# GpSimd's sums of ScalarE's products over 1024 columns made as two sums of 512, one for each unit of eight examples

## The chip, the cores and the metric

The kernel runs on one core of one Trainium2 chip. The metric is the device time of one execution in microseconds (us). Engines are called by the short names of the profile: PE is TensorE's matmul part and PEld its weight load, DVE is VectorE, ACT is ScalarE, POOL is GpSimd, SP is SyncE.

## The reference

A recommendation tower in fp32: 1024 examples, 39 fields each with an embedding of 16 numbers, three cross layers, then a small MLP.

```python
def _L0_rec_ref(inputs, f0, f1, f2):          # inputs: examples x 39 fields x 16
    x0 = inputs
    xk = inputs
    outs = []
    for W in filters:                          # f0, f1, f2
        ...
        z = jnp.einsum('bfd,bgd->bfgd', x0, xk).reshape(b, f * g, d)
        cur = jnp.einsum('bpd,pm->bmd', z, W)  # 128 maps
        outs.append(cur)
        xk = cur
    result = jnp.concatenate(outs, axis=1)
    return jnp.sum(result, axis=-1)
...
z = _L0_rec_ref(e, L0_rec_f0, L0_rec_f1, L0_rec_f2)
h = jnp.concatenate([z, dense_ctx], axis=1)
h = jnp.maximum(h @ W_top1 + b_top1, 0.0)
h = jnp.maximum(h @ W_top2 + b_top2, 0.0)
y = h @ W_top3
```

The second cross layer is the costly one: for each example and each of its 16 dimensions, x2 = sum over 39 fields f of x0[f] * (x1 @ W2[f]).

## The kernel before, in words

The 1024 examples are 32 chunks of 32 examples (`g` = 0 to 31); four chunks are a tile of 128 examples. A chunk is four units of 8 examples, and 8 examples by 16 dimensions are the 128 partitions of a unit. A chunk has 20 slots `u`. Slots 0 to 9 work on units 0 and 1 (the first half), slots 10 to 19 on units 2 and 3. A half of a chunk has the number `q`. Slot u of a half is field group `k` = u mod 10, four fields wide (three in group 9). Every engine runs one program written out slot by slot, and semaphores alone tie the engines together.

- **PE** (`layer2`, L479) makes for each slot and each of its two units (i = 0, 1) one PSUM bank: three matmuls of 512 columns, x1 times the weights of four fields. There are six banks in a ring (`ps_ring`), so bank number n + 6 can be started only when bank n has been read. PE's program also holds the first cross layer of the next chunk (L455, L450), the four matmuls that make the third layer's products of the chunk before (`gram`, L488) and the MLP of the tile before (L499, L515, L524).
- Who empties a bank depends on the group. **ACT** takes groups 0, 2, 5 and 7 (`ON_ACT`): it multiplies each field's 128 columns by x0 (L669, four operations for a bank), writes group 0 to `prod` and the others to `later`, a buffer of two places (`LATER`). **DVE** takes groups 1, 3, 4, 6, 8 and 9: it multiplies and adds into `acc` in one operation for each field and unit (L833; L830 for the first field), in turn for unit 0 and unit 1, so unit 0 of a group is done with the seventh of its eight operations.
- **POOL** adds up what ACT wrote (`fold`): after groups 2, 5 and 7 it adds `later` to `prod` (L409, both units in one operation of 1024 columns). It waits for ACT's second bank. After group 7 it halves the sum twice (L413, L417) and after group 9 it adds DVE's `acc` to it (L425), which gives `x2t`, the input of L488. ACT may overwrite a place of `later` when the sum two before has been made (`s_fold`). POOL's program also holds the gathers of the embedding rows four chunks ahead (L389, ten for a chunk, on even slots ahead of the sum of that slot; twenty in chunk 0).
- Between its groups **DVE** has the products for the first layer of the chunk after next: `pairs` = `pairs` * `same` (L785, 117 partitions by 512, both inputs in SBUF), seven for a chunk, at the end of slots 6, 8, 10, 12, 14, 16 and 18; in slots 2 to 24 counted from the start there are fourteen, closer together. Two splits (L810, L791) and a reduction (L796) follow. Chunks 30 and 31 have no L785.

Of the kernel before, what the change touches and what calls it, by code (L numbers as in the profile page):

```python
# [40 lines left out]
TSLOTS = CHUNKS * SLOTS  # L41
ON_ACT = (0, 2, 5, 7)
NA = len(ON_ACT)
RING = 6
SPLIT = (2, 5)
SPLIT_FROM = 2
# [86 lines left out]
def act_banks(q, k):  # L133

    return 2 * (NA * q + ON_ACT.index(k) + 1)

# [14 lines left out]
def build(nc, t_ids, t_first, t_table, t_ctx, t_wu, t_wl, t_w1, t_w2, t_top1, t_b1, t_top2, t_b2, t_top3,  # L151
          t_ident, t_mask, x0_dram, xt_dram, t_out):
    with ExitStack() as ctx:
# [133 lines left out]

        def folded(v):

            return (NA + 1) * (v // (NA - 1)) + v % (NA - 1) + 1  # L290

        def pair_of(n, i):

# [89 lines left out]
        def _(pool):  # L383
# [16 lines left out]
            def fold(q, k):  # L400
                g, h = q // 2, q % 2
                part = prod[:, q % 2, :, :]
                at = (NA + 1) * q
                for a in range(1, NA):
                    if k == ON_ACT[a]:
                        pool.wait_ge(s_prod, act_banks(q, k))
                        if a > 1:
                            pool.wait_ge(s_fold, at + a - 1)
                        nc.gpsimd.tensor_tensor(part, part, later[:, later_at(q, a), :, :], ALU.add  # L409
                                                ).then_inc(s_fold, 1)  # L410
                if k == ON_ACT[-1]:
                    pool.wait_ge(s_fold, at + NA - 1)
                    nc.gpsimd.tensor_tensor(part[:, :, 0:2 * P], part[:, :, 0:2 * P],  # L413
                                            part[:, :, 2 * P:4 * P], ALU.add
                                            ).then_inc(s_fold, 1)
                    pool.wait_ge(s_fold, at + NA)
                    nc.gpsimd.tensor_tensor(part[:, :, 0:P], part[:, :, 0:P],  # L417
                                            part[:, :, P:2 * P], ALU.add
                                            ).then_inc(s_fold, 1)
                if k == GROUPS - 1:  # L420
                    pool.wait_ge(s_fold, at + NA + 1)
                    pool.wait_ge(s_acc, dve_ops(q, k))
                    if h == 0:
                        wait(pool, s_gram_ps, UNITS * (g - 1))
                    nc.gpsimd.tensor_tensor(x2t[:, g % 2, 2 * h:2 * h + 2, :], part[:, :, 0:P],  # L425
                                            acc[:, q % 2, :, :], ALU.add).then_inc(s_x2t, 1)
# [507 lines left out]
```

## Time and profile before

| | |
|---|---|
| median of 3 runs | 1311.54 us (1309.66 to 1312.22) |
| the profiled execution, its own time | 1310.29 us |
| its span in the trace | 1308.5 us |
| PE busy | 1263.3 us (97%) |
| DVE busy | 1076.8 us (82%) |
| POOL busy | 994.9 us (76%) |
| ACT busy | 789.0 us (60%) |
| granted clock of PE, mean over the span | 0.999 of full speed |

The span is the time from the first to the last instruction of the program; the execution took 1.8 us more. Busy time of PE is modelled, and neighbouring matmuls overlap in it, so that 97% does not mean that nothing could be saved there; a bank that comes late shows as idle time in front of a matmul.

### The profile page before, as it was taken

The numbers are of one execution on the slowest core, as the hardware profiler recorded it, in microseconds if no ns is written. First come the engines' busy times: TensorE is split into PE (matmuls) and PEld (weight loads), VectorE is DVE, ScalarE is ACT, GpSimd is POOL, SyncE is SP. The second block draws the span as 40 slices with busy tenths as digits, with TensorE's granted clock in tenths as the row PEclk, the third lists the DMA queues.
The fourth block names the chain that finished last, engine by engine and source line by source line (L and its number), as shares of the span: only waits on it lengthen the run. The fifth ranks groups of instructions, "written<-read, shape, count | busy, mean of one in ns | idle before, by whom it ended". The sixth has DMA issues, their size and how long they took to land.

```text
span 1308.5 us, 20227 instructions
## 1 busy us (share of the span) xinstructions
PE 1263.3 (97%) x5676; PEld 981.4 (75%) x5676; DVE 1076.8 (82%) x3310; ACT 789.0 (60%) x2634; POOL 994.9 (76%) x708
## 2 busy tenths in 40 slices
PE   2898999999999999999999999999999999999998
PEld 2566777877778777887778877788777877778777
DVE  3799998789986898878997899878998789986883
ACT  1456666466655666556665566655666466655672
POOL 6889888768886788858886788867888768853563
PEclk9999999999999999999999999999999999999999
DMA  5443332123222332223222242222223133222000
GB/s 180 104 107 87 95 96 63 54 50 69 63 55 58 46 72 62 61 48 65 60 63 56 48 71 63 64 46 56 63 64 69 48 51 68 62 55 56 2 1 1
DMA packets 182087, 81.95 MB, mean 63 GB/s; under 512 B 139740, under 2 KB 151005, under 8 KB 181975
## 3 DMA queue, kind: packets, MB, share of 16 engines
q1 hardware_dynamic: 103518, 70.80, 21.5%
q10 hardware_dynamic: 68216, 7.29, 3.9%
q0 software_dynamic: 10240, 2.58, 2.5%
q8 instruction: 45, 0.74, 0.2%
q14 instruction: 68, 0.55, 0.1%
HBM read 74.12 MB, written 6.49 MB: 62 GB/s over the span
## 4 chain that ended last, share of the span: by engine, by line
PE 83%; DVE 11%; issue 3%; DMA 2%; POOL 1%; ACT 0%; SPq 0%; ACTq 0%; POOLq 0%; DVEq 0%
PE ps_ring L479 57%; PE ps_l L455 10%; DVE acc L833 8%; PE ps_mlp L499 5%; PE ps_ring L488 4%; PE ps_l L450 3%; PE ps_mlp L515 2%; PE ps_mlp L524 1%; DVE pairs L785 1%; DMA pairs<-x_dram 1%; DVE x1l L791 1%; POOL emb L389 1%; DVE sum_next L796 1%; PE ps_mlp L564 1%; DMA x_dram<-emb 0%
## 5 line engine op out<-in xcount | busy, mean ns | idle before, releaser
L833 DVE SCALAR_TENSOR_TENSOR acc<-ps_ring,x0t,acc 128x128 f32<-128x128 f32 x2816 | 768.6, 341 | 143.9 <-PE ps_ring L479 143.3
L409 POOL TENSOR_TENSOR prod<-prod,later 128x1024 f32<-128x1024 f32 x192 | 460.6, 2399 | 214.5 <-ACT later L669 212.8
L479 PE MATMUL ps_ring<-wh,x1h 128*128 128x512 f32 (+1 forms) x1280 | 588.2, 460 | 15.4 <-DVE acc L833 13.4
L669 ACT ACTIVATE later<-ps_ring,x0t 128x128 f32<-128x128 f32 x1536 | 418.5, 384 | 303.0 <-PE ps_ring L479 282.9
L479 PE MATMUL ps_ring<-wl,x1h 128*128 128x512 f32 (+1 forms) x1280 | 499.6, 390 | 0.0
L479 PE MATMUL ps_ring<-wh,x1l 128*128 128x512 f32 (+1 forms) x1280 | 497.6, 389 | 0.0
L389 POOL DMA_INDIRECT emb<-in_table,rows_of x320 | 334.3, 1045 | 66.9 <-issue 38.1
L479 PEld LDWEIGHTS ps_ring<-wh,x1h 128*128 128x128 f32 x1280 | 241.3, 188 | 107.0 <-issue 29.5
L479 PEld LDWEIGHTS ps_ring<-wl,x1h 128*128 128x128 f32 x1280 | 241.8, 189 | 70.7 <-issue 27.1
L479 PEld LDWEIGHTS ps_ring<-wh,x1l 128*128 128x128 f32 x1280 | 240.7, 188 | 52.4
L785 DVE TENSOR_TENSOR pairs<-pairs,same 117x512 f32<-117x512 f32 x224 | 216.7, 970 | 14.5 <-DMA pairs<-x_dram 14.5
L669 ACT ACTIVATE prod<-ps_ring,x0t 128x128 f32<-128x128 f32 x512 | 139.5, 383 | 132.5 <-PE ps_ring L479 132.5
L455 PE MATMUL ps_l<-pairs,ws 117*128 117x512 f32 x328 | 167.7, 594 | 0.7 <-DVE pairs L785 0.5
L679 ACT ACTIVATE diag<-x0t,mask 128x160 f32<-128x160 f32 x256 | 126.2, 635 | 3.1 <-ACT y L725 3.1
L413 POOL TENSOR_TENSOR prod<-prod 128x512 f32<-128x512 f32 x64 | 100.4, 1569 | 5.0
L488 PE MATMUL ps_ring<-diag,x2t 128*128 128x320 f32 x256 | 89.6, 432 | 1.2 <-POOL x2t L425 1.2
L499 PEld LDWEIGHTS ps_mlp<-gram,w 128*128 128x128 f32 x546 | 74.9, 191 | 16.0 <-issue 10.1
L830 DVE TENSOR_SCALAR acc<-ps_ring,x0t 128x128 f32<-128x128 f32 x128 | 44.0, 346 | 39.4 <-PE ps_ring L479 39.0
L455 PEld LDWEIGHTS ps_l<-pairs,ws 117*128 117x128 f32 x328 | 62.2, 190 | 18.1 <-DVE pairs L785 3.3
L499 PE MATMUL ps_mlp<-gram,w 128*128 128x128 f32 x546 | 75.5, 274 | 0.0
L691 ACT COPY gram<-ps_ring 128x320 f32<-128x320 f32 x128 | 59.3, 463 | 17.7 <-PE ps_ring L488 14.6
L488 PEld LDWEIGHTS ps_ring<-diag,x2t 128*128 128x128 f32 x256 | 48.0, 188 | 18.3 <-issue 6.9
(56 smaller groups left out, 552.9 us busy)
## 6 DMA issues: line engine op xcount, KB each, us to landing
pairs<-x_dram SPq DMA_DIRECT2D x221, 234.0 KB
same<-x_dram SPq DMA_DIRECT2D x32, 234.0 KB
emb<-in_table,rows_of POOLq DMA_INDIRECT x320
xt_dram<-spread ACTq DMA_DIRECT2D x32, 80.0 KB
x0t<-xt_dram SPq DMA_DIRECT2D x32, 80.0 KB, 3.2
gram<-in_w SPq DMA_DIRECT2D x3, 832.0 KB, 7.8
w<-in_w SPq DMA_DIRECT2D x13, 192.0 KB
x_dram<-emb ACTq DMA_DIRECT2D x32, 72.0 KB, 2.7
```

What stands on the lines that cost most here:

```text
L389: pool.indirect_dma_start(emb[0:m, n % AHEAD, k, :], None, t_table, bass.IndirectOffsetOnAxis(ap=rows_of[0:m, n, k:k + 1].bitcast(U32), ax ...
L409: nc.gpsimd.tensor_tensor(part, part, later[:, later_at(q, a), :, :], ALU.add).then_inc(s_fold, 1)
L413: nc.gpsimd.tensor_tensor(part[:, :, 0:2 * P], part[:, :, 0:2 * P], part[:, :, 2 * P:4 * P], ALU.add).then_inc(s_fold, 1)
L455: nc.tensor.matmul(ps_l1[:, :], ws[:, i, :], pairs[:, i, :], start=first, stop=last).then_inc(s_l1, 1)
L479: mm = nc.tensor.matmul(out, x[:, g % 2, P * s:P * s + P], w[:, cols], start=(m == 0), stop=(m == 2))
L488: nc.tensor.matmul(ring("gram", g, s)[:, 0:FC * UB], x2t[:, g % 2, s, :], diag[:, g % 2, s, :, :].rearrange("p f b -> p (f b)"), start=Tru ...
L499: mm = nc.tensor.matmul(ps_mlp[:, 0:P], w2[:, f, :], gram[:, column(f), :], start=(f == 0), stop=(f == FIELDS - 1))
L669: ins = nc.scalar.mul(to[:, i, P * n:P * n + P], ring("y", j, i)[:, P * n:P * n + P], x0t[:, g % 3, f % 4, 2 * h + i, f // 4:f // 4 + 1])
L679: ins = nc.scalar.mul(diag[:, g % 2, :, :, b].rearrange("p s (j k) -> p j s k", j=4), x0t[:, g % 3, :, :, :], mask[:, b:b + 1])
L691: nc.scalar.copy(gram[:, :, at:at + UB], ring("gram", g, s)[:, 0:FC * UB].rearrange("p (f b) -> p f b", b=UB)).then_inc(s_gram, 1)
L785: nc.vector.tensor_tensor(pairs[:, i, :], pairs[:, i, :], same[:, n % 2, :], ALU.mult).then_inc(s_z1, 1)
L833: nc.vector.scalar_tensor_tensor(to, src, x0, to, ALU.mult, ALU.add).then_inc(s_acc, 1)
```

## The change

Each sum of 1024 columns becomes two sums of 512 columns, the first for unit 0 and the second for unit 1. The first waits for ACT's first bank of the group, the second for its second bank. Each waits also for the sum of the same unit one group earlier. The sums are counted in `s_fold`, so a half has eight counts in place of five, and the numbers that others wait for (`folded`, the waits of L413, L417 and L425) are changed to match: ACT waits, as before, until both units of the sum two before are done.

```diff
+SUMS = 2 * (NA - 1) + 2
...
         def folded(v):
 
-            return (NA + 1) * (v // (NA - 1)) + v % (NA - 1) + 1
+            return SUMS * (v // (NA - 1)) + 2 * (v % (NA - 1)) + 2
...
-                at = (NA + 1) * q
+                at = SUMS * q
                 for a in range(1, NA):
                     if k == ON_ACT[a]:
-                        pool.wait_ge(s_prod, act_banks(q, k))
-                        if a > 1:
-                            pool.wait_ge(s_fold, at + a - 1)
-                        nc.gpsimd.tensor_tensor(part, part, later[:, later_at(q, a), :, :], ALU.add
-                                                ).then_inc(s_fold, 1)
+                        for i in range(2):
+                            pool.wait_ge(s_prod, act_banks(q, k) - 1 + i)
+                            if a > 1:
+                                pool.wait_ge(s_fold, at + 2 * (a - 2) + i + 1)
+                            nc.gpsimd.tensor_tensor(part[:, i, :], part[:, i, :],
+                                                    later[:, later_at(q, a), i, :], ALU.add
+                                                    ).then_inc(s_fold, 1)
                 if k == ON_ACT[-1]:
-                    pool.wait_ge(s_fold, at + NA - 1)
+                    pool.wait_ge(s_fold, at + SUMS - 2)
...
-                    pool.wait_ge(s_fold, at + NA)
+                    pool.wait_ge(s_fold, at + SUMS - 1)
...
                 if k == GROUPS - 1:
-                    pool.wait_ge(s_fold, at + NA + 1)
+                    pool.wait_ge(s_fold, at + SUMS)
```

POOL is the only engine whose instructions change. In the second half of a chunk of the steady state its program was, from the gathers of slot 10 to the sum that makes `x2t` (the semaphores that an instruction waits for stand in brackets):

```order
L389 DMA emb<-in_table,rows_of 128x16 x2
L409 TENSOR_TENSOR prod<-prod,later 128x1024 [waits s_prod]
L389 DMA emb<-in_table,rows_of 128x16
L409 TENSOR_TENSOR prod<-prod,later 128x1024 [waits s_fold,s_prod]
L389 DMA emb<-in_table,rows_of 128x16
L409 TENSOR_TENSOR prod<-prod,later 128x1024 [waits s_fold,s_prod]
L413 TENSOR_TENSOR prod<-prod 128x2x256 [waits s_fold]
L417 TENSOR_TENSOR prod<-prod 128x2x128 [waits s_fold]
L389 DMA emb<-in_table,rows_of 96x16
L425 TENSOR_TENSOR x2t<-prod,acc 128x256 [waits s_acc,s_fold]
```

The same place of the changed program, where the lines from the sums on are two or three higher:

```order
L390 DMA emb<-in_table,rows_of 128x16 x2
L411 TENSOR_TENSOR prod<-prod,later 128x512 [waits s_prod] x2
L390 DMA emb<-in_table,rows_of 128x16
L411 TENSOR_TENSOR prod<-prod,later 128x512 [waits s_fold,s_prod] x2
L390 DMA emb<-in_table,rows_of 128x16
L411 TENSOR_TENSOR prod<-prod,later 128x512 [waits s_fold,s_prod] x2
L416 TENSOR_TENSOR prod<-prod 128x2x256 [waits s_fold]
L420 TENSOR_TENSOR prod<-prod 128x2x128 [waits s_fold]
L390 DMA emb<-in_table,rows_of 96x16
L428 TENSOR_TENSOR x2t<-prod,acc 128x256 [waits s_acc,s_fold]
```

Nothing has moved past anything else: each sum stands twice, and the gathers and the later sums keep their places.

## Rows read from the trace of the kernel before

**Rows 1.** The page: the chain that ended last, by engine.

```profile
PE 83%; DVE 11%; issue 3%; DMA 2%; POOL 1%; ACT 0%; SPq 0%; ACTq 0%; POOLq 0%; DVEq 0%
```

**Rows 2.** Windows, chunks 1 and 3: length, busy us (x instructions) of each engine.

```profile
79.10:120.90 41.80, 36.54 (x145) 26.27 (x146) 41.80 (x112) 24.11 (x80) 38.69 (x28) 1.00 0.36 89
157.40:193.30 35.90, 35.62 (x146) 26.78 (x144) 33.00 (x105) 23.93 (x80) 31.23 (x23) 1.00 0.39 99
```

**Rows 3.** Waits, whole span: who waited for whom, us in total, times, longest.

```profile
POOL prod L409 <- ACT later L669: 212.8, 106, 5.8
...
ACT later L669 <- POOL prod L409: 19.1, 11, 3.2
...
PEld ps_ring L479 <- ACT gram L691: 7.6, 24, 0.3
```

**Rows 4.** Instructions on `prod`, whole span: durations in ns, min/median/max.

```profile
L409 POOL TENSOR_TENSOR prod<-prod,later x192: 2363/2399/2428, 48.1 to 1284.1; 128x1024 f32<-128x1024 f32 x192
L413 POOL TENSOR_TENSOR prod<-prod x64: 1266/1624/1642, 62.7 to 1286.5; 128x512 f32<-128x512 f32 x64
```

**Rows 5.** L785 on DVE, whole span: durations in ns, min/median/max.

```profile
L785 DVE TENSOR_TENSOR pairs<-pairs,same x224: 672/692/3240, 29.3 to 1218.5; 117x512 f32<-117x512 f32 x112
```

**Rows 6.** Timeline, chunk 14, first half: start, us, instruction, [idle before].

```profile
608.44 2.39 POOL L409 TENSOR_TENSOR prod<-prod,later 128x1024 f32<-128x1024 f32 x1
...
610.43 0.96 DVE L785 TENSOR_TENSOR pairs<-pairs,same 117x512 f32<-117x512 f32 x1
...
610.91 1.64 POOL L413 TENSOR_TENSOR prod<-prod 128x512 f32<-128x512 f32 x1
```

**Rows 7.** Timeline, chunk 14, second half, from group 5 on.

```profile
620.94 0.89 ACT L669 ACTIVATE later<-ps_ring,x0t 128x128 f32<-128x128 f32 x3 [1.67 <-PE ps_ring L479]
...
621.71 0.64 ACT L669 ACTIVATE later<-ps_ring,x0t 128x128 f32<-128x128 f32 x2
...
622.11 0.68 DVE L785 TENSOR_TENSOR pairs<-pairs,same 117x512 f32<-117x512 f32 x1
...
622.21 0.91 ACT L669 ACTIVATE later<-ps_ring,x0t 128x128 f32<-128x128 f32 x3
...
623.20 2.42 POOL L409 TENSOR_TENSOR prod<-prod,later 128x1024 f32<-128x1024 f32 x1 [1.77 <-ACT later L669]
...
625.76 0.96 POOL L389 DMA_INDIRECT emb<-in_table,rows_of  x1
...
625.85 0.50 PE L479 MATMUL ps_ring<-wh,x1h 128*128 128x512 f32 x1 [0.27 <-DVE acc L833]
...
625.97 0.68 DVE L785 TENSOR_TENSOR pairs<-pairs,same 117x512 f32<-117x512 f32 x1
```

**Rows 8.** Timeline, chunk 16, second half, from group 5 on.

```profile
693.55 1.14 ACT L669 ACTIVATE later<-ps_ring,x0t 128x128 f32<-128x128 f32 x4 [1.33 <-PE ps_ring L479]
...
695.13 0.68 DVE L785 TENSOR_TENSOR pairs<-pairs,same 117x512 f32<-117x512 f32 x1
...
696.93 2.15 DVE L833 SCALAR_TENSOR_TENSOR acc<-ps_ring,x0t,acc 128x128 f32<-128x128 f32 x8
...
699.50 0.39 PE L479 MATMUL ps_ring<-wh,x1h 128*128 128x512 f32 x1
```

**Rows 9.** Timeline, chunk 1.

```profile
82.96 0.95 POOL L389 DMA_INDIRECT emb<-in_table,rows_of  x1 [0.30 <-issue]
83.03 3.84 DVE L785 TENSOR_TENSOR pairs<-pairs,same 117x512 f32<-117x512 f32 x2
83.92 2.39 POOL L409 TENSOR_TENSOR prod<-prod,later 128x1024 f32<-128x1024 f32 x1
```

**Rows 10.** Timeline, the end of the last chunk.

```profile
1283.85 3.45 DVE L833 SCALAR_TENSOR_TENSOR acc<-ps_ring,x0t,acc 128x128 f32<-128x128 f32 x13 [0.35 <-PE ps_ring L479]
1284.06 2.37 POOL L409 TENSOR_TENSOR prod<-prod,later 128x1024 f32<-128x1024 f32 x1 [0.95 <-ACT later L669]
...
1289.42 0.81 PE L488 MATMUL ps_ring<-diag,x2t 128*128 128x320 f32 x2 [1.17 <-POOL x2t L425]
```

## The prediction

> **What bounds the kernel now.** I read the page first. The chain that ended last is 83% PE and 11% DVE, and POOL is 1% of it [rows 1]. So the path runs on PE, and leaves it only where a bank of the ring is emptied late. Then the windows, one for each chunk. Chunk 3 takes 35.90 us with PE busy for 35.62, chunk 1 takes 41.80 us with PE busy for 36.54 and DVE for all 41.80 [rows 2]. The reader should see two regimes: in the first two chunks DVE is the limit, later PE is. The chunks repeat in fours to a few hundredths of a us, so that what one group of rows shows for chunk 14 or 16 holds for each chunk of its kind.
>
> The waits say where the edited instruction matters. POOL's sums waited 212.8 us for ACT, and ACT waited 19.1 us for them, in 11 places [rows 3]. Nearly all of POOL's waiting is slack that costs nothing; it is what the change spends.
>
> What remains is the place where POOL and DVE meet. L785 takes 672 ns at best and 3240 ns at worst [rows 5], a spread that the accumulating operations of DVE do not have. The reason is in [rows 6]: L785 starts at 610.43, 0.40 us before the sum of 608.44 ends at 610.83, and takes 0.96 us, 0.28 more than alone. The halving sum behind it starts at 610.91, while L785 runs, and takes 1.64 us in place of 1.27. So a sum and L785 exclude each other, the later one stands still, and the delay is what is left of the earlier one. A sum that was never overtaken has 2363 to 2428 ns in all 192 cases [rows 4].
>
> **The change, part by part.** *Cost of the sums.* The trace has no contiguous sum of 512 columns. The nearest is the halving sum, also 512 columns, at 1266 ns when nothing stood in its way [rows 4]. Two of them are 2.53 us, and between dependent sums POOL leaves 0.08 us (608.44 + 2.39 to 610.91 [rows 6]). So a pair occupies 2.61 us against 2.40: 192 times 0.21 us are 40 us more of POOL. It lies in the 212.8 us of waiting for ACT. Lower bound: half of 2399, which is no added work at all; upper: 1.62 us each if L785 stands in front of every one, 160 us, still covered in the steady state but not in the first two chunks.
>
> *The waits.* No engine gets a new wait, and ACT waits for the same moment as before. The first sum can start one bank earlier. In [rows 7] ACT's eight operations start 0.26 us apart and last 0.38 (two of them 0.64, the row of 621.71). The fourth starts at 621.71, so the first bank ends at 622.09; the eighth ends at 623.12, and POOL follows 0.08 us later, at 623.20. So the first sum is to start at 622.17 and the pair to end at 624.8 in place of 625.6.
>
> *Where the earlier start lands.* DVE's L785 of slot 14 starts at 622.11 [rows 7]: until now 1.1 us ahead of the sum, now within 0.06 us of it. Behind it on DVE stand the split, the reduction and group 6, and PE waits for unit 0 of group 6: it idles until 625.85, released by DVE [rows 7]. This is the one place in the steady state where DVE holds PE. If the sum goes first, L785 ends 0.57 us behind it (610.83 to 611.39 [rows 6]): 622.17 + 1.27 + 0.57 = 624.01 in place of 622.79, 1.22 us late, and PE is late by the same. Some of it comes back, as PE also has short waits for ACT's copy of the third layer's products, up to 0.3 us each in 24 places [rows 3], one of them right behind this one, and a PE that comes later does not wait there. I take 0.17 off, about half of that: 1.05 us a chunk. It is so in the chunks of this kind and of the next, 2, 3, 6, 7 to 26, 27: 14 chunks, **+14.7 us**. If L785 goes first, this term is nothing. The order of the two is the unknown of this change. Rows for "POOL first": in [rows 9] two L785 take 3.84 us from 83.03 on; the first, if it took the usual 0.68, was over at 83.71, 0.21 us before the sum's start at 83.92, and yet the second ends at 86.87, behind the sum. So POOL can hold the resource before its recorded start. There the sum stood ready behind a gather; at 622.17 it would come out of a wait, and so have less of that lead. I put POOL first at 0.46, DVE first at 0.54, and the latter falls apart into three cases below, so that POOL first is the likeliest course.
>
> The Trainium skill, page "SBUF — State Buffer", section "SBUF: two separate sides", says that the port pair which the two engines share is an exclusive lock, held for the whole instruction by whichever starts first. By recorded starts that rule gives slot 14 to DVE, and this term would be zero; the rows of chunk 1 point the other way. Which of the two decides here is the first rival below.
>
> *Every fourth chunk (4, 8 to 28).* In chunk 16 the first bank of group 5 ends at 694.69 and L785 starts at 695.13 [rows 8]. The first sum runs from 694.77 to 696.04, surely ahead, and L785 ends at 696.61, 0.80 late. Group 6 takes 2.15 us for eight operations, and its unit 0 ends one operation, 0.26 us, ahead of the group: 699.08 - 0.26 = 698.82. PE needed it at 699.50 [rows 8]. With 0.08 us for the signal, as from ACT to POOL, that is 0.60 us of slack. Left: 0.2 us, 7 times, **+1.4 us**. In the chunks like 17 the same L785 comes a whole us ahead of ACT's first bank; they gain slack and nothing else.
>
> *First halves.* The pair of group 7 in chunk 14 ends near 610.3 in place of 610.83, so that the halving sum is now ahead of the L785 of 610.43 and delays it by 0.8 where it was 0.28. I reckon that PE has nearly that much slack there, as in [rows 8]; I take 0.1 us in 7 chunks, **+0.7 us**.
>
> *The first two chunks.* DVE is the limit there, and ten L785 stand behind sums for up to 2.5 us, as the one that ends at 86.87 [rows 9]. A sum of half the length blocks for at most 1.27 us. Chunk 1 is 5.9 us longer than chunk 3 [rows 2], which bounds the gain there; chunk 0 can add a little. Against it: POOL is nearly full there (38.69 of 41.80 us [rows 2]), a pair costs 0.21 us more and is cut into by L785, and ACT's waits for sums, up to 3.2 us [rows 3], grow. I take **-3 us**, between -8 and +2.
>
> *The end.* The last sum starts at 1284.06 and PE waits 1.17 us for `x2t` [rows 10]. The pair starts a bank earlier, at 1283.0, and ends at 1285.6 in place of 1286.4; the rest of POOL's chain moves with it. DVE's last operation ends at 1287.30, the halvings at 1287.8, so all of it counts: **-0.8 us**.
>
> **Sum.** 14.7 + 1.4 + 0.7 - 3 - 0.8 = +13.0 us on the profiled execution's 1310.29 us (1308.5 of span and 1.8 around it): 1323.3. That execution lies 1.25 us below the median shown, so the median is put at 1324.5; I say **1324**.
>
> **The rivals.** *DVE first, and nothing in its place (0.17).* L785 starts 0.06 us ahead by the rows, and DVE's instructions overlap their forerunners by 0.08 us, so it may hold the resource before POOL is awake. Then the sum waits until about 622.65, ends at 623.9, its second at 625.3, and the steady state stays as it is: 1.4 + 0.7 - 3 - 0.8, 1310 us, no measurable change.
>
> *The loss one slot later (0.13).* With DVE first in slot 14, the gather of slot 16 starts at 625.4 and not 625.76, and the sum of group 7 stands ready behind it from 625.5 on, just the case of [rows 9]. L785 of slot 16 starts at 625.97. If the waiting sum takes the resource, L785 ends at about 628.3 in place of 626.65; group 9 is 1.6 us late, and PE, if it has for its unit 0 the 0.60 us of slack of [rows 8], loses 1.0 us a chunk: 14.0 + 1.4 + 0.7 - 3.8 = 12.3, 1323 us, the same time from another place.
>
> *Faster (0.24).* The decisive point is again DVE's being first at both places, and then that the first two chunks give more than 3 us: each blocked L785 there is shorter by 1.1 us, and where chunk 1 is longer than PE's own work, PE was waiting on DVE. With -7 there, -0.8 at the end and nothing elsewhere: 1303 to 1306 us. Against it speaks POOL's full load there.
>
> *Everything collides (0.1).* POOL first in slot 14 and again in 16: DVE is 2.5 us late, PE 2.0 us in 14 chunks: up to 1338 us.
>
> **How the numbers follow.** POOL first in slot 14 alone, the forecast, has 0.36, the same with a second collision 0.1, the loss in slot 16 alone 0.13: together 0.59 for slower. DVE first with small gains and losses that cancel has 0.17, the faster case 0.24. About 0.2% of the time, 2.6 us, is what a measurement of this kernel tells from no change. So faster 0.24, same 0.17, slower 0.59. The range leaves out the worst collisions and the best of the first chunks: 1305 to 1331; the likeliest case alone has 1319 to 1328.
>
> **What the profile would show.** In chunk 14 the L785 of slot 14 at 1.9 us in place of 0.68, PE idle before the bank of slot 18 at 1.5 us in place of 0.27, chunks 3, 7 and so on about 37 us long in place of 35.9, chunks like 17 unchanged. The sums of 512 columns at 1.27 us where nothing blocks them. PE's last wait for `x2t` near 0.4 us. I am wrong if L785 of slots 14 and 16 keep their 0.68 us.

## The result

The changed kernel takes **1337.69 us** (median of 4 runs, 1336.31 to 1338.67); the kernel before took 1310.6 us on the same chip. The ratio is 1.0208, with a 95% interval of 1.0195 to 1.0221: 27 us slower. I had forecast 1324, between 1305 and 1331. The sign was right, the size was half of what came, and it came from another slot than I said.

The profiled execution has a span of 1334.5 us, 26.0 more than before. In the changed file the lines from the sums on are two or three higher: the sums are L411, the products L788 (before L785), DVE's accumulating operation L836, the halving sum L416, the matmul of a bank L482, ACT's multiplication L672, the gather L390.

The page of the changed kernel, busy time by engine and the chain that ended last:

```profile
PE 1270.4 (95%) x5676; PEld 978.8 (73%) x5676; DVE 1088.5 (82%) x3310; ACT 789.1 (59%) x2634; POOL 1046.3 (78%) x900
...
PE 74%; DVE 13%; issue 7%; POOL 5%; ACT 0%; DMA 0%; POOLq 0%; SPq 0%; ACTq 0%
```

POOL has 51 us more work than before, and the chain, 83% PE in [rows 1], is now 74% PE, with more DVE and POOL in it. The windows of chunks 1, 3 and 4 of the changed kernel (length, then busy us and count of PE, PEld, DVE, ACT and POOL, granted clock, DMA share, GB/s):

```profile
76.55:120.67 44.12, 38.39 (x144) 27.48 (x145) 41.95 (x104) 25.42 (x85) 40.61 (x36) 0.96 0.35 87
157.35:195.22 37.87, 36.22 (x145) 26.66 (x145) 35.03 (x105) 23.98 (x80) 32.77 (x29) 1.00 0.38 94
195.22:235.73 40.51, 39.11 (x175) 30.00 (x175) 35.85 (x111) 24.26 (x81) 34.78 (x30) 1.00 0.25 60
```

And chunks 3 and 4 of the kernel before, cut at the same events (the start of a chunk's first bank on PE):

```profile
157.35:193.30 35.95, 35.67 (x146) 26.83 (x145) 33.05 (x106) 23.93 (x80) 31.27 (x23) 1.00 0.39 99
193.30:231.88 38.58, 38.58 (x176) 30.16 (x175) 33.87 (x108) 24.23 (x81) 32.47 (x24) 1.00 0.28 64
```

Chunk 3 starts at 157.35 us in both kernels. Counted from the first bank, though, the first three chunks take 119.20 us in place of 118.43; the first bank is 0.75 us sooner, and the two cancel in these two executions. From there on chunk 3 is 1.92 us longer and chunk 4 1.93, at the same granted clock, and the pattern holds to the end. The periods from chunk to chunk, in us, worked out from the first banks in the timelines:

```
chunk     0      1      2      3      4      5      6      7      8
before  40.08  41.85  36.51  35.95  38.58  45.85  36.51  35.95  38.59
after   38.39  44.12  36.68  37.87  40.51  45.85  36.51  37.87  40.48
```

Every fourth chunk from 3 on and every fourth from 4 on, seven of each up to 27 and 28, is 1.92 us longer: 14 times 1.92 is 26.9 us. The end, from the first bank of the last chunk on, takes 52.43 us in place of 53.27, which is -0.84. Together 26.1 us, against 26.0 in the spans.

The waits of the changed kernel, whole span (who waited for whom, us in total, times, longest):

```profile
POOL prod L411 <- ACT later L672: 173.7, 99, 5.7
PEld ps_ring L482 <- DVE acc L836: 54.9, 51, 3.6
PE ps_ring L482 <- DVE acc L836: 28.7, 46, 3.2
ACT later L672 <- POOL prod L411: 10.7, 4, 4.4
```

And two rows of the same view of the kernel before:

```profile
PEld ps_ring L479 <- DVE acc L833: 21.8, 31, 3.5
PE ps_ring L479 <- DVE acc L833: 13.4, 19, 3.2
```

POOL's waiting for ACT shrank from 212.8 us [rows 3] to 173.7, so the added 43 us of sums were paid out of slack, as forecast. ACT waits for sums less than before. What grew is PE's waiting for DVE: 15.3 us more on the matmuls in 27 more places, about two for each of the 14 chunks, and 33.1 us more on the weight loads. Durations on `prod`, whole span, in ns, min/median/max, answering to [rows 4]:

```profile
L411 POOL TENSOR_TENSOR prod<-prod,later x384: 1264/1296/1777, 48.8 to 1311.1; 128x512 f32<-128x512 f32 x192
L416 POOL TENSOR_TENSOR prod<-prod x64: 1278/1614/1825, 63.4 to 1312.5; 128x512 f32<-128x512 f32 x64
```

The same view of the products, answering to [rows 5]:

```profile
L788 DVE TENSOR_TENSOR pairs<-pairs,same x224: 673/685/3464, 29.0 to 1245.3; 117x512 f32<-117x512 f32 x112
```

### Slots 14 to 16 of chunk 14

The timeline of the changed kernel, second half of chunk 14 from group 5 on and the start of chunk 15 (start, us, instruction, [idle before <- releaser]):

```profile
632.46 0.88 ACT L672 ACTIVATE later<-ps_ring,x0t 128x128 f32<-128x128 f32 x3 [1.67 <-PE ps_ring L482]
...
633.22 0.64 ACT L672 ACTIVATE later<-ps_ring,x0t 128x128 f32<-128x128 f32 x2
...
633.62 0.68 DVE L788 TENSOR_TENSOR pairs<-pairs,same 117x512 f32<-117x512 f32 x1
633.68 3.03 POOL L411 TENSOR_TENSOR prod<-prod,later 128x512 f32<-128x512 f32 x2 [0.55 <-ACT later L672]
...
635.80 2.18 ACT L672 ACTIVATE later<-ps_ring,x0t 128x128 f32<-128x128 f32 x8 [1.17 <-PE ps_ring L482]
...
636.86 0.96 POOL L390 DMA_INDIRECT emb<-in_table,rows_of  x1 [0.16 <-POOL prod L411]
...
637.49 3.45 DVE L788 TENSOR_TENSOR pairs<-pairs,same 117x512 f32<-117x512 f32 x1
...
637.84 2.54 POOL L411 TENSOR_TENSOR prod<-prod,later 128x512 f32<-128x512 f32 x2
...
640.46 1.61 POOL L416 TENSOR_TENSOR prod<-prod 128x512 f32<-128x512 f32 x1
...
640.86 2.15 DVE L836 SCALAR_TENSOR_TENSOR acc<-ps_ring,x0t,acc 128x128 f32<-128x128 f32 x8
...
642.81 0.50 PE L482 MATMUL ps_ring<-wh,x1h 128*128 128x512 f32 x1 [0.90 <-DVE acc L836]
...
644.96 0.50 PE L482 MATMUL ps_ring<-wh,x1h 128*128 128x512 f32 x1 [0.49 <-DVE acc L836]
```

These rows answer to [rows 7]. In **slot 14** L788 starts at 633.62 and the first sum at 633.68, 0.06 us apart as forecast. L788 keeps its 0.68 us; the two sums take 3.03 in place of 2.54, so it was the sum that stood still. That is so in all 14 chunks of these kinds.

In **slot 16** it is the other way round. ACT's first bank of group 7 is ready at 636.96 (the fourth of eight operations 0.26 us apart, from 635.80, 0.38 long). POOL is then in the gather, until 637.82. L788 has a recorded start of 637.49, 0.35 us ahead of the sum's 637.84, and yet ends at 640.94: both sums lie between. The second ends at 640.38, and L788 ends 0.56 us behind it, the distance that [rows 6] showed for a product behind a sum. L788 is 2.77 us late in every one of the 14 chunks. Group 8 on DVE starts at 640.86, and PE, which had only one idle stretch here before, of 0.27 us, gets two more, 0.90 and 0.49 us, both released by DVE.

What PE loses by them, worked out from the starts of the banks in the two timelines, counted from the start of chunk 14: bank 0 of slot 1 of chunk 15 comes 1.45 us later than before, bank 0 of slot 2 1.82 later, bank 1 of slot 2 1.92, and all that follow 1.92. Nothing of it is given back.

**Chunk 16**, answering to [rows 8]:

```profile
710.14 2.99 POOL L411 TENSOR_TENSOR prod<-prod,later 128x512 f32<-128x512 f32 x2 [0.72 <-ACT later L672]
...
710.50 1.48 DVE L788 TENSOR_TENSOR pairs<-pairs,same 117x512 f32<-117x512 f32 x1
...
714.07 0.48 PE L482 MATMUL ps_ring<-wh,x1h 128*128 128x512 f32 x1
```

L788 is 0.80 us late, to the hundredth as forecast, and the bank of 714.07 has no idle time ahead of it that DVE ended. In the first half of chunk 14, answering to [rows 6]:

```profile
619.88 2.54 POOL L411 TENSOR_TENSOR prod<-prod,later 128x512 f32<-128x512 f32 x2
...
621.95 1.03 DVE L788 TENSOR_TENSOR pairs<-pairs,same 117x512 f32<-117x512 f32 x1
...
622.50 1.64 POOL L416 TENSOR_TENSOR prod<-prod 128x512 f32<-128x512 f32 x1
```

The product is 0.35 us late, where it was 0.28, and not 0.8: it began 0.47 us before the pair ended, and got the turn between the pair and the halving sum.

**Chunk 1**, answering to [rows 9], and the **end**, answering to [rows 10]:

```profile
83.18 0.95 POOL L390 DMA_INDIRECT emb<-in_table,rows_of  x1 [0.30 <-issue]
...
83.73 3.53 DVE L813 TENSOR_TENSOR zl<-pairs,zh 117x512 fp32r<-117x512 f32 x1
...
84.14 2.57 POOL L411 TENSOR_TENSOR prod<-prod,later 128x512 f32<-128x512 f32 x2
...
1309.85 2.54 POOL L411 TENSOR_TENSOR prod<-prod,later 128x512 f32<-128x512 f32 x2 [0.82 <-ACT later L672]
...
1310.67 3.45 DVE L836 SCALAR_TENSOR_TENSOR acc<-ps_ring,x0t,acc 128x128 f32<-128x128 f32 x13 [0.35 <-PE ps_ring L482]
```

In chunk 1 it is DVE's split behind a gather that waits for a whole pair of halved sums: 3.53 us in place of 0.68. At the end the last pair starts 0.82 us before DVE's last group, where the sum of 1024 columns started 0.21 us behind it [rows 10]. PE's last wait for `x2t` fell from 1.17 us to 0.33 (its row says `0.33 <-POOL x2t L428`).

### The profile page after: what moved, and what is told of

Read it like the earlier page. It is cut to its first block, busy times and chain, and to the rows that moved or that the text cites. A ratio compares the mean times of both kernels' runs of the same rounds, so it can differ in the third digit from the quotient of the medians.

```text
span 1334.5 us, 20547 instructions
## 1 busy us (share of the span) xinstructions
PE 1270.4 (95%) x5676; PEld 978.8 (73%) x5676; DVE 1088.5 (82%) x3310; ACT 789.1 (59%) x2634; POOL 1046.3 (78%) x900
## 4 chain that ended last, share of the span: by engine, by line
PE 74%; DVE 13%; issue 7%; POOL 5%; ACT 0%; DMA 0%; POOLq 0%; SPq 0%; ACTq 0%
PE ps_ring L482 50%; DVE acc L836 11%; PE ps_l L458 8%; PE ps_mlp L502 5%; PE ps_ring L491 4%; POOL emb L390 3%; PE ps_l L453 3%; PE ps_mlp L518 2%; POOL prod L411 1%; PE ps_mlp L527 1%; DVE pairs L788 1%; DVE x1l L794 1%; PE ps_mlp L567 1%; DVE sum_next L799 1%; POOL prod L416 0%
## 5 line engine op out<-in xcount | busy, mean ns | idle before, releaser
L836 DVE SCALAR_TENSOR_TENSOR acc<-ps_ring,x0t,acc 128x128 f32<-128x128 f32 x2816 | 768.6, 342 | 152.1 <-PE ps_ring L482 151.8
L411 POOL TENSOR_TENSOR prod<-prod,later 128x512 f32<-128x512 f32 x384 | 503.8, 1335 | 175.5 <-ACT later L672 173.7
L482 PE MATMUL ps_ring<-wh,x1h 128*128 128x512 f32 (+1 forms) x1280 | 585.1, 457 | 34.9 <-DVE acc L836 28.7
L672 ACT ACTIVATE later<-ps_ring,x0t 128x128 f32<-128x128 f32 x1536 | 418.4, 384 | 330.0 <-PE ps_ring L482 319.0
L482 PE MATMUL ps_ring<-wl,x1h 128*128 128x512 f32 (+1 forms) x1280 | 499.5, 390 | 0.0
L482 PE MATMUL ps_ring<-wh,x1l 128*128 128x512 f32 (+1 forms) x1280 | 497.6, 389 | 0.0
L390 POOL DMA_INDIRECT emb<-in_table,rows_of x320 | 341.1, 1066 | 66.6 <-issue 37.4
L482 PEld LDWEIGHTS ps_ring<-wh,x1h 128*128 128x128 f32 x1280 | 241.2, 188 | 139.9 <-DVE acc L836 54.9
L482 PEld LDWEIGHTS ps_ring<-wl,x1h 128*128 128x128 f32 x1280 | 241.8, 189 | 66.6 <-issue 23.5
L482 PEld LDWEIGHTS ps_ring<-wh,x1l 128*128 128x128 f32 x1280 | 240.7, 188 | 52.5
L788 DVE TENSOR_TENSOR pairs<-pairs,same 117x512 f32<-117x512 f32 x224 | 225.7, 1010 | 13.7 <-DMA pairs<-x_dram 13.7
L672 ACT ACTIVATE prod<-ps_ring,x0t 128x128 f32<-128x128 f32 x512 | 139.6, 383 | 130.6 <-PE ps_ring L482 130.6
L416 POOL TENSOR_TENSOR prod<-prod 128x512 f32<-128x512 f32 x64 | 98.4, 1537 | 5.0
L428 POOL TENSOR_TENSOR x2t<-prod,acc 128x256 f32<-128x256 f32 x64 | 50.2, 784 | 16.6 <-DVE acc L836 13.9
```

Of the source, the lines that this page charges most:

```text
L390: pool.indirect_dma_start(emb[0:m, n % AHEAD, k, :], None, t_table, bass.IndirectOffsetOnAxis(ap=rows_of[0:m, n, k:k + 1].bitcast(U32), ax ...
L411: nc.gpsimd.tensor_tensor(part[:, i, :], part[:, i, :], later[:, later_at(q, a), i, :], ALU.add).then_inc(s_fold, 1)
L482: mm = nc.tensor.matmul(out, x[:, g % 2, P * s:P * s + P], w[:, cols], start=(m == 0), stop=(m == 2))
L672: ins = nc.scalar.mul(to[:, i, P * n:P * n + P], ring("y", j, i)[:, P * n:P * n + P], x0t[:, g % 3, f % 4, 2 * h + i, f // 4:f // 4 + 1])
L788: nc.vector.tensor_tensor(pairs[:, i, :], pairs[:, i, :], same[:, n % 2, :], ALU.mult).then_inc(s_z1, 1)
L836: nc.vector.scalar_tensor_tensor(to, src, x0, to, ALU.mult, ALU.add).then_inc(s_acc, 1)
```

## The experiments

Three theories stood after the result. **Slot 16**: the whole loss comes from there, where a sum that is ready behind a running gather gets ahead of a product that begins during the gather, and its second half follows at once. **Load**: it lies in the added instructions of POOL, their waits, their counting, or the products standing still wherever they do. **First chunks**: a good part comes from there. (The letters in the expectations are those of each text itself.) All times are device medians; the ratio is to the kernel before on the same chip.

| kernel | us (runs) | before | ratio, 95% interval |
|---|---|---|---|
| the change | 1337.69 (4) | 1310.6 | 1.0208 [1.0195, 1.0221] |
| e1, second half waits for the first | 1326.76 (4) | 1309.52 | 1.0132 [1.0115, 1.0149] |
| e2, group 7 whole | 1312.66 (10) | 1309.52 | 1.0015 [1.0005, 1.0024] |
| e3, only group 7 halved | 1308.92 (10) | 1309.52 | 0.9997 [0.9988, 1.0007] |
| e4, both halves wait for both banks | 1313.35 (10) | 1309.52 | 1.0026 [1.0017, 1.0036] |
| e5, e4 and e1 together | 1313.20 (10) | 1311.42 | 1.0021 [1.0012, 1.0031] |
| e6, a product moved, halves | 1327.70 (4) | 1311.42 | 1.0142 [1.0120, 1.0164] |
| e7, a product moved, whole sums | 1327.48 (4) | 1311.42 | 1.0148 [1.0117, 1.0179] |
| e8, gather behind the sums | 1314.88 (6) | 1311.42 | 1.0031 [1.0018, 1.0044] |
| e9, three places in `later` | 1336.13 (4) | 1309.68 | 1.0204 [1.0177, 1.0231] |
| e10, chunks 0 and 1 halved | 1313.07 (9) | 1309.68 | 1.0021 [1.0011, 1.0031] |
| e11, chunks 30 and 31 halved | 1309.18 (11) | 1309.68 | 0.9997 [0.9988, 1.0006] |
| e12, gather ahead of group 5 | 1321.04 (4) | 1309.68 | 1.0088 [1.0072, 1.0103] |

### e1: the second half waits for the first

```diff
-                            if a > 1:
-                                pool.wait_ge(s_fold, at + 2 * (a - 2) + i + 1)
+                            if a > 1 or i == 1:
+                                pool.wait_ge(s_fold, at + 2 * (a - 1) + i)
```

> The second sum of 512 columns also waits for the first to be complete. Theory A (the trace of the changed kernel: L788 of slot 16 stands still for 2.77 us in 14 chunks, because the first half of group 7's pair took the shared resource ahead of it and the second half, already ready, followed without letting DVE in): now DVE gets in between the halves, L788 of slot 16 is 1.4 to 1.6 us late in place of 2.77, PE loses about 1.0 us in place of 1.9 in each of the 14 chunks: about 1324 us. Theory B (the loss is POOL's added work, 40 us and more): one more wait on POOL makes it no faster than the changed kernel, 1337 us or above.

Slots 14 to 16 of chunk 14 in this kernel, timeline:

```profile
631.45 2.18 ACT L672 ACTIVATE later<-ps_ring,x0t 128x128 f32<-128x128 f32 x8 [1.17 <-PE ps_ring L482]
...
632.69 0.96 POOL L390 DMA_INDIRECT emb<-in_table,rows_of  x1
...
633.14 2.40 DVE L788 TENSOR_TENSOR pairs<-pairs,same 117x512 f32<-117x512 f32 x1
...
633.67 3.02 POOL L411 TENSOR_TENSOR prod<-prod,later 128x512 f32<-128x512 f32 x2
```

The first sum still gets ahead of a product that started 0.53 us earlier by the record; the second doesn't, since DVE gets its turn between them (3.02 us for the pair in place of 2.54). L788 is 1.71 us late in place of 2.77, and that in 12 chunks, 6, 7 and so on to 26, 27. Chunks 7 and 8 are 1.25 us longer in place of 1.92, and so is each later chunk of their kinds. Chunks 3 and 4 have the periods of before: POOL runs behind in chunks 2 and 3 of this execution, and its gather and its sums meet the product of slot 16 at other moments (it is 0.24 and 0.26 us late). 12 times 1.25 is 15 us, and the first three chunks take 120.9 us from the first bank on in place of 118.4; the kernel takes 17 us more than before in place of 27. So the two halves did block as one, and that is 0.67 of the 1.92 us. (The edit also lets a first half wait for both sums of the group before; they are long done by then.)

### e2 and e3: which group

`HALVED` names the sums that are halved: 1, 2 and 3 are those of groups 2, 5 and 7. The diff is that of e2; e3 has `(3,)`.

```diff
-SUMS = 2 * (NA - 1) + 2
+HALVED = (1, 2)
+AT = [sum(2 if b in HALVED else 1 for b in range(1, a)) for a in range(NA + 1)]
+SUMS = AT[NA] + 2
...
-                        for i in range(2):
-                            pool.wait_ge(s_prod, act_banks(q, k) - 1 + i)
+                        for i in range(2) if a in HALVED else (slice(0, 2),):
+                            pool.wait_ge(s_prod, act_banks(q, k) - (i == 0))
```

> Groups 2 and 5 in halves, group 7 as one sum of 1024 columns that waits for both banks. Theory A: group 7's sum becomes ready (ACT's second bank) only after L788 of slot 16 has started, so nothing is blocked there: within 3 us of the kernel before, 1308 to 1313 us. Theory B: two thirds of the added sums are still there, so two thirds of the 27 us: about 1328 us.

> Groups 2 and 5 as before, group 7 alone in halves. The gather of slot 16 then starts where it did before, about 0.2 us ahead of L788 of slot 16 in place of 0.6. Theory A, if a ready sum takes the resource only late in the gather in front of it: L788 goes first, about 1311 us. Theory A, if it takes it as soon as the gather has started: L788 is 2.6 us late or more, as in the changed kernel, 1334 to 1340 us. Theory B: a third of the 27 us, about 1320 us.

With group 7 whole the product of slot 16 keeps its 0.68 us and all chunks from 3 on have the periods of before. With only group 7 halved they have them too. From chunk 3 on neither part of the change costs anything alone: group 7 must be halved for its first sum to be ready so early, and group 5 must be halved for the gather of slot 16 to start so early. The timeline of e3, chunk 14 (its sums are L413, its product L790, its gather L392):

```profile
623.62 2.17 ACT L674 ACTIVATE later<-ps_ring,x0t 128x128 f32<-128x128 f32 x8 [1.18 <-PE ps_ring L484]
...
625.08 0.96 POOL L392 DMA_INDIRECT emb<-in_table,rows_of  x1
...
625.32 0.68 DVE L790 TENSOR_TENSOR pairs<-pairs,same 117x512 f32<-117x512 f32 x1
```

The first bank is as early against the product as in the changed kernel (about 0.55 us in both), but the gather began only 0.24 us ahead of it, not 0.63. What e2 loses (0.15%) lies, in its profile, in the first three chunks, 121.1 us from the first bank on against 118.4.

### e4 and e5: both halves wait for ACT's second bank

```diff
-                            pool.wait_ge(s_prod, act_banks(q, k) - 1 + i)
+                            pool.wait_ge(s_prod, act_banks(q, k))
```

e5 has this and the wait of e1.

> All three groups in halves, but both halves wait for ACT's second bank, as the whole sum did before. Theory A: the collision of slot 16 needs the early start, so it is gone; a pair is 0.2 us longer than one sum: within 3 us of the kernel before, 1309 to 1314 us. Theory B: the same number of sums as in the changed kernel, so the same time, 1337 us.

> Both halves wait for ACT's second bank, and the second half also waits for the first. The kernel with late halves lost 3.8 us, all of it in the first two chunks, with L788 standing still for 80.8 us in total against 65.0 before. Theory A (a ready second half follows the first without letting DVE in): with a wait between them DVE's total falls below 65 us and the first two chunks are shorter than with late halves: 1308 to 1312 us. Rival D (what costs in the first two chunks is POOL's longer occupation, not DVE's standing still): as late halves or worse, 1313 to 1317 us.

Here each sum has the doubled instruction count and the new counting, but not the earlier start. All chunks from 3 on have the periods of before in both kernels, so the cost of two instructions in place of one is nothing in the steady state, and the theory of the load has no ground there. In e4 the products stand still for more time in all than in the changed kernel (81 us over the span against 74), and PE does not lose by it: where they stand still decides, not how much.

Both kernels are 0.2 to 0.3% slower than before. The first three chunks take 121.0 and 121.4 us from the first bank on, in place of 118.4. The end adds 0.2 and 0.4 us, since the last `x2t` comes later. The profiled execution of e4 is 1.8 us longer there, but 1.6 of it lie in one row of PE, at a granted clock of 0.84, where the kernel before (second row) had 1.00:

```profile
1293.36 10.56 PE L567 MATMUL ps_mlp<-gram,w 128*128 128x128 f32 x78 [0.51 <-ACT gram L694]
1291.29 8.97 PE L564 MATMUL ps_mlp<-gram,w 128*128 128x128 f32 x78 [0.52 <-ACT gram L691]
```

So what I wrote ahead of e5, that all of e4's loss is in the first two chunks, was too much. And e5 missed what theory A of its text expected. With the wait between the halves the products stand still for 12 us before chunk 3 starts, in place of 18 before the change and 19 in e4, and yet the first three chunks are no shorter. The time, 1313.20 against 1311.42, is in the range of its rival D, that POOL's longer occupation costs there; nothing else here shows that it does.

### e6 and e7: the product of slot 16 moved away

`MULT_AT` is the list of slots after which the seven products stand; e7 is the kernel before with the same list.

```diff
-MULT_AT = (6, 8, 10, 12, 14, 16, 18)
+MULT_AT = (4, 6, 8, 10, 12, 14, 18)
```

> The changed kernel with the product of slot 16 moved away: products at slots 4, 6, 8, 10, 12, 14, 18. Theory A: group 7's early pair finds no L788 to block in slot 16, so the 27 us are gone: 1307 to 1313 us. Theory B (added work on POOL): 1335 us or more.

> The kernel before with its products at slots 4, 6, 8, 10, 12, 14, 18: what the moving does by itself. Both theories: within 3 us of the kernel before, 1307 to 1312 us, since PE waits for DVE only at slot 18 and by 0.27 us, and the moved product stood behind that place.

To take the product out of slot 16 the list moves all of the first six two slots ahead. The time of 1307 to 1313 that I expected was missed: this move costs 16 us by itself, with whole sums too. In the profiles they lie in five chunks (6, 10, 14, 18 and 22 of e7, 10, 14, 18, 22 and 26 of e6), each 2.2 to 3.9 us longer. One reason is that products now come before their data. One row of e7's waits:

```profile
DVE pairs L785 <- DMA pairs<-x_dram: 23.5, 10, 8.6
```

(before it were 14.5 us in 4 places). Another is that a product of slot 12 now meets a sum that stands ready behind a gather, here a whole one, in chunks 6, 10 and 14 of e7:

```profile
302.15 0.95 POOL L389 DMA_INDIRECT emb<-in_table,rows_of  x1 [0.30 <-issue]
303.00 3.07 DVE L785 TENSOR_TENSOR pairs<-pairs,same 117x512 f32<-117x512 f32 x1
303.12 2.40 POOL L409 TENSOR_TENSOR prod<-prod,later 128x1024 f32<-128x1024 f32 x1
```

Between e6 and e7 the halves are the only difference: 1327.70 us (1324.75 to 1330.86) with them and 1327.48 (1325.31 to 1333.59) without. These times spread too widely to show less than some 3 us, but chunks 3, 7 and so on and 4, 8 and so on have the periods of before in both profiles. With no product in slot 16 the 1.92 us are gone.

### e8: the gather of slot 16 moved to slot 18

```diff
-                    gather(g + AHEAD, u // 2)
+                    for k in {16: (), 18: (8, 9)}.get(u, (u // 2,)):
+                        gather(g + AHEAD, k)
```

> The changed kernel with the gather of slot 16 moved behind group 7's sums, to slot 18. POOL then waits idle for ACT's first bank of group 7, which comes within 0.1 us of L788's start, as it does in slot 14, where L788 went first. Theory A1 (a sum has a lead only while it stands ready behind a gather): L788 of slot 16 goes first, 14 times 1.9 us are gone: 1309 to 1313 us. Theory A2 (the lead has nothing to do with the gather): L788 is blocked for 2.8 us as before, 1337 us.

Timeline of e8, chunk 14 (sums L412, product L789):

```profile
628.43 2.17 ACT L673 ACTIVATE later<-ps_ring,x0t 128x128 f32<-128x128 f32 x8 [1.18 <-PE ps_ring L483]
...
629.65 2.98 POOL L412 TENSOR_TENSOR prod<-prod,later 128x512 f32<-128x512 f32 x2 [0.30 <-ACT later L673]
...
630.12 1.36 DVE L789 TENSOR_TENSOR pairs<-pairs,same 117x512 f32<-117x512 f32 x1
```

Without the gather POOL comes out of its wait, begins the first half 0.47 us ahead of the product, and the product is 0.68 us late; the second half does not get ahead of it. Chunks 3 and 4 are 0.23 us longer. 0.68 late costs 0.23 here and 1.71 cost 1.25 in e1, which leaves DVE a slack of about 0.45 us; in the changed kernel 2.77 cost 1.92, which leaves 0.85, and why that is more is not settled.

### e9: a third place in `later`

```diff
-LATER = 2
+LATER = 3
```

> The changed kernel with a third place in the buffer of ScalarE's products, so that ScalarE hardly waits for GpSimd's sums. Theory A (the 27 us come from slot 16 of 14 chunks, where the two sums hold VectorE off; ScalarE's waits cost only in the first two chunks): chunks of kinds 2 and 3 stay 1.9 us longer than before, 1334 to 1338 us, and the time to the start of chunk 2 falls by up to 3 us. Rival (part of the 27 us comes from ScalarE's waits for sums that are counted in pairs): 1310 to 1330.

1336.13 us, not told apart from the changed kernel, and from chunk 4 on its chunks have the periods of the changed kernel to a few hundredths of a us: ACT's waits for sums are no part of the loss there. Chunks 0 and 1 together are 8.6 us shorter than in the changed kernel, where I had put up to 3, but chunk 2 is 7.7 longer. With e4 and e5 the theory of the load is out for the chunks from 3 on.

### e10 and e11: the first and the last two chunks alone

Both have the function `halved(q)`, and the halves of chunks for which it is false have whole sums. The diff is that of e10; e11 has `q >= 60`.

```diff
+def halved(q):
+
+    return q < 4
...
-                        for i in range(2):
-                            pool.wait_ge(s_prod, act_banks(q, k) - 1 + i)
+                        for i in range(2) if halved(q) else (slice(0, 2),):
+                            pool.wait_ge(s_prod, act_banks(q, k) - (i == 0))
```

> Halved sums in chunks 0 and 1 alone, sums of 1024 columns elsewhere. By the trace of the changed kernel, chunk 2 started 0.6 us later than before, counted from the first bank: 1310 to 1313 us, a loss of 0 to 3. My forecast's term of -3 us (shorter blocking frees VectorE, which is the limit there) would give 1306 to 1308.

> Halved sums in chunks 30 and 31 alone, where no product of pairs is left on VectorE. The forecast's last term alone: -0.8 us, a ratio of 0.9994, 1309 to 1310 us, since the last x2t is ready 0.8 us sooner. Rival: the gain at the end is only a shift of work and nothing comes back, ratio 1.000.

The first two chunks alone cost 0.21% (0.11 to 0.31), 2.8 us, where I had put a gain of 3. In its profile chunk 3 starts 121.3 us after the first bank, 2.9 later than before (118.4). The last two chunks alone give 0.5 us by the medians, an interval that includes no change; in the profile the end takes 52.47 us, and 53.27 before, so the 0.8 us are there but too small to be told by time.

### e12: the gather of slot 16 ahead of group 5's sums

```diff
-                elif g + AHEAD < ALL and u % 2 == 0:
-                    gather(g + AHEAD, u // 2)
+                elif g + AHEAD < ALL and (u % 2 == 0 or u == 15) and u != 16:
+                    gather(g + AHEAD, (u + 1) // 2)
```

> The changed kernel with the gather of slot 16 moved to slot 15, ahead of group 5's two sums. It then runs from about 633.4 to 634.4 us in chunk 14, while the first of them becomes ready at 633.6, beside the start of VectorE's product of slot 14 at 633.62. Theory A (a sum that stands ready behind a running gather takes the shared resource, and its partner follows): that product now ends 1.4 to 2.8 us late in 14 chunks where it was on time, VectorE reaches group 6 that much later, TensorE waits 1 to 2.5 us, and slot 16 behaves as with the gather moved to slot 18: 1325 to 1350 us. Rival (the two sums of group 7 win for another reason than the gather, such as their place in the chunk): slot 14 keeps its 0.68 us; 1313 to 1318 us if slot 16 is free of the collision, 1337 if it is not.

I expected the collision in slot 14 of 14 chunks, and 1325 us or more. It came in six chunks, 4, 8 and so on to 24, and the time was 1321.04. Chunk 16, timeline:

```profile
701.83 1.14 ACT L672 ACTIVATE later<-ps_ring,x0t 128x128 f32<-128x128 f32 x4 [1.33 <-PE ps_ring L482]
...
702.65 0.94 POOL L390 DMA_INDIRECT emb<-in_table,rows_of  x1 [0.30 <-issue]
...
703.43 3.27 DVE L788 TENSOR_TENSOR pairs<-pairs,same 117x512 f32<-117x512 f32 x1
703.61 2.53 POOL L411 TENSOR_TENSOR prod<-prod,later 128x512 f32<-128x512 f32 x2
```

This product was 0.80 us late in the changed kernel, where POOL came out of a wait; with the gather in front both sums get ahead of it, and it is 2.59 late. In chunk 14 the product of slot 14 starts at 629.94, 0.03 us behind ACT's first bank and 0.20 us behind the gather's start, and is not late at all. So the gather can be put in front of another pair and the collision follows it, but not for every timing. I had overlooked that the sum must be ready some time before the product. The 11 us are made up of several things: in the profile the first three chunks take 4.3 us more than before, the six chunks themselves are 1.0 us longer, and 3, 7 and so on to 27 are 0.22 longer, with the product of slot 16 0.68 us late as in e8.

### What the cases say together

The table has the cases that bear on it, from chunk 2 on: products of DVE that began while POOL was in a gather with a sum next. The columns, from the timelines, are how long before the product the bank that this sum waits for was ready, how long before it the gather had begun (a gather takes 0.96 us), and how late the product was. The sum is a halved one, but a whole one in e2, e7 and the kernel before.

| case | bank ready before | gather begun before | product late |
|---|---|---|---|
| the change, slot 16, 14 chunks | 0.55 | 0.63 | 2.77 |
| e1, slot 16, 12 chunks | 0.55 | 0.45 | 1.71 |
| e7, slot 12, 3 chunks | 0.25 to 0.28 | 0.85 | 2.39 |
| e12, slot 14, 6 chunks | 0.45 | 0.78 | 2.59 |
| e3, slot 16, 14 chunks | 0.55 | 0.24 | 0 |
| e4, slot 16, 14 chunks | 0.48 behind | 0.10 | 0 |
| e2, slot 16, 14 chunks | 0.48 behind | 0.64 | 0 |
| before, slot 16, 14 chunks | 0.49 behind | 0.22 | 0 |
| e3, slot 16, 6 other chunks | 0.18 | 0.66 | 0 |
| e12, slot 14, 13 other chunks | 0.03 | 0.17 to 0.22 | 0 |
| e12, slot 14, chunk 3 | 0.03 | 0.94 | 0 |

The product loses when both times are long enough, and only then: the bank ready more than 0.18 us before it (0.25 was enough), and the gather begun more than 0.24 us before it (0.45 was enough). No product from chunk 2 on in the fourteen profiles goes against that; in chunks 0 and 1 some do, as told at the end. In the kernel before neither condition was met. The change moved both: halving group 7 brought the bank forward by a bank, halving group 5 brought the gather forward by 0.42 us. That is why e2 and e3 each undo the 1.92 us.

No kernel here beats the one before by more than its interval; e3 and e11 come nearest, at 0.9997.

## Why the prediction was wrong

**What bounds the kernel**: right. PE sets the time, and DVE is the one that holds it; POOL's added 51 us were covered by its waiting for ACT. The sum's price, 2.61 us forecast for a pair, was 2.54 (1264 ns at best for one), with no gap between the two.

**The order at slot 14, +14.7 us: the step that failed.** I put the sum first at 0.46, as the likeliest course, leaning on the rows of chunk 1 where a sum stood ready behind a gather. DVE went first in all 14 chunks, the sum waited, and this term was 0. The starts were 0.06 us apart as worked out; only who goes first was wrong. The Trainium skill, page "SBUF — State Buffer", section "SBUF: two separate sides", has whichever starts first hold the shared port pair for its whole instruction; at slot 14 the recorded starts (633.62 and 633.68) agree with it, and I had argued against it. At slot 16 the recorded starts do not tell who holds it: 637.49 for the product, 637.84 for the sum, and the sum went first.

**The loss one slot later, a rival at 0.13: the mechanism that came, with its size off.** That the sign came out right is owed to this rival and not to the step of the forecast; of the two products whose 0.68 us were to tell that I was wrong, the one of slot 14 kept them and the one of slot 16 did not. The place, the gather that comes earlier, the sum ready behind it and the product that it overtakes were as described (the gather forecast at 625.4 in place of 625.76; measured against DVE it came 0.42 us earlier). I put the product 1.6 us late and PE's loss at 1.0 us a chunk. The product was 2.77 late and PE lost 1.92, since the second half followed the first without giving DVE its turn. In e1, where it had to wait for the first, the product was 1.71 late and PE lost 1.25, nearer to that estimate. The rest is slack: I took 0.60 us, and e8, e1 and the result give 0.45, 0.46 and 0.85. With 1.92 in place of 1.0 and the terms below, the sum would have been 26.9 - 0.8, 1336.4 us for the profiled execution; its span and 1.8 around it make 1336.3.

**Every fourth chunk, +1.4: 0.** The product was 0.80 us late as worked out. PE did not wait: the slack was at least 0.8, not 0.6.

**First halves, +0.7: 0.** The product got its turn between the pair and the halving sum, and was 0.35 late, not 0.8.

**The first two chunks, -3: wrong in sign.** In the profiled executions chunk 3 starts at the same time, 157.35 us, but by e10, which has them alone, they cost 2.8 us (1.4 to 4.1). The reason for the term was that a shorter sum blocks DVE for less. In the changed kernel the products do stand still for less before chunk 3 starts (15 us in all in place of 18), but the three chunks take 119.2 us from the first bank on, and not less than 118.4. Two ready halves can also block as one there: the split of chunk 1 stood still for 2.85 us. Neither decides: e3 has such a split too (3.52 us) and loses nothing, and e5 has the products standing still for 12 us and the first three chunks at 121.4. So DVE's standing still is not what sets the time of these chunks, and what does is not settled. They took 118.2 to 122.8 us in the fourteen profiled kernels, and at least one of the three chunks had a granted clock of 0.89 to 0.97 in each, the kernel before included. e11, whose first chunks have the code of before, divides the time differently between chunks 0 and 1 (37.2 and 44.2 us against 40.1 and 41.9).

**The end, -0.8**: right, -0.84 in the span.

The range failed because its upper side came from collisions priced one sum at a time. "Everything collides", at 1338, had the size for another reason, a collision in slot 14 that did not happen.

## What to carry to other kernels

Where two engines exclude each other, a piece of work cut in two only gives the other its turn if something stands between the pieces: two that are both ready block like one, and a wait for the first's own semaphore opened the door here (2.77 us late became 1.71). When an edit lets an engine start earlier, follow everything behind it on that engine and ask next to whom it now lands; here the loss needed both a gather that came 0.42 us earlier, behind the sums of group 5, and a sum of group 7 that was ready a bank sooner. Two edits that each cost next to nothing (0.15% and nothing measurable) can cost 2% together, so ask of each part of a change what it does to the other's margins.

## What the runs showed of the hardware

- The recorded start of an instruction does not say who holds what POOL and DVE share. A sum that stood ready behind a gather went ahead of a product whose recorded start lay 0.12 to 0.53 us before its own (e7, e12, the change, e1). A sum that came out of a wait did not, with 0.06 us between the starts.
- Two sums with nothing between them ran as one block (2.54 us, and a product ended 0.56 us behind the second). When the product had begun during the first of them, as in chunk 16 (710.14 and 710.50), it got its turn between them. Why the one and not the other stays open.
- Of two products in a row, the second was not late in some of the first chunks although the sum had long been ready behind the gather (chunk 0 of e3, 53.81 us; the gather had begun 0.8 us before). In [rows 9] it was. This is open as well.
